# Retention and expert block: early projections in the expert banks by pairs of tiles, rotary sums partly on GpSimd, and another last expert group

**Profiler page.** One profiled execution on the slowest core, in us unless ns is written; L12 is line 12 of the kernel. 1 busy time (PEld: TensorE's weight loads), 2 busy tenths in 40 slices (PEclk: granted clock), 3 DMA queues, 4 the chain that ended last, 5 costly groups with the idle time before them and its releaser, 6 DMA issues.

```text
span 152.0 us, 3283 instructions
## 1 busy us (share of the span) xinstructions
PE 137.3 (90%) x1230; PEld 103.8 (68%) x1230; DVE 101.0 (66%) x277; ACT 84.1 (55%) x146; POOL 47.5 (31%) x68
## 2 busy tenths in 40 slices
PE   5699879766899999999999999999999989999980
PEld 5599768645787887986858678666567646575630
DVE  2677999865697497682999869639924846445311
ACT  3258919331375678878493745638296357761220
POOL 5346999027360072540005552207030300000000
PEclk9999999999999999999999999999999999999998
DMA  4999300000000000004920194100007800011002
GB/s 160 359 326 314 137 2 0 0 4 4 0 0 0 6 0 4 0 2 106 357 98 6 51 325 180 55 19 0 4 4 294 317 10 0 6 41 30 0 0 69
DMA packets 7924, 12.51 MB, mean 82 GB/s; under 512 B 1202, under 2 KB 5452, under 8 KB 7908
## 3 DMA queue, kind: packets, MB, share of 16 engines
q1 hardware_dynamic: 7492, 11.77, 22.9%
q10 hardware_dynamic: 416, 0.52, 1.0%
HBM read 11.20 MB, written 1.10 MB: 81 GB/s over the span
## 4 chain that ended last, share of the span: by engine, by line
PE 59%; DVE 15%; POOL 8%; DMA 6%; ACT 5%; issue 4%; POOLq 1%; DVEq 0%; ACTq 0%
PE bY L1127 15%; PE bA L1042 5%; PE bU L968 5%; PE bU L970 4%; PE bU L969 4%; PE bA L1012 3%; PE bA L1036 3%; DMA CB<-scratch 3%; PE bM L1061 3%; PE bM L1052 2%; POOL RS L309 2%; PE bY L960 2%; DMA X<-x 2%; DVE SC L674 2%; PE bA L968 2%
## 5 line engine op out<-in xcount | busy, mean ns | idle before, releaser
L451 ACT ACTIVATE HB<-bU,UB 128x512 f32<-128x512 f32 x36 | 24.5, 687 | 22.4 <-PE bU L970 19.9
L1127 PE MATMUL bY<-HG,DW 128*128 128x512 f32 x64 | 32.9, 598 | 0.0
L968 PE MATMUL bU<-XH,UWH 128*128 128x512 f32 x36 | 22.5, 625 | 0.0
L795 DVE TENSOR_TENSOR HG<-CB,HB 128x512 f32<-128x512 f32 x24 | 15.9, 683 | 4.4 <-ACT HB L451 2.1
L314 POOL TENSOR_SCALAR MS<-SS 128x8 f32<-128x8 f32 x8 | 1.6, 198 | 40.6 <-DVE SS L693 40.5
L970 PE MATMUL bU<-XH,UWL 128*128 128x512 f32 x36 | 14.2, 395 | 0.0
L969 PE MATMUL bU<-XL,UWH 128*128 128x512 f32 x36 | 14.1, 392 | 0.0
L968 PE MATMUL bA<-WH,XH 128*128 128x256 f32 x44 | 13.6, 309 | 0.1
L316 POOL TENSOR_TENSOR RR<-MS,NHALF 128x8 f32<-128x8 f32 x8 | 13.1, 1638 | 0.7
L1127 PEld LDWEIGHTS bY<-HG,DW 128*128 128x128 f32 x64 | 11.2, 189 | 2.2 <-issue 0.5
L969 PE MATMUL bA<-WL,XH 128*128 128x256 f32 x44 | 12.3, 279 | 0.0
(11 more groups left out here) (124 smaller groups left out, 304.5 us busy)
## 6 DMA issues: line engine op xcount, KB each, us to landing
CB<-scratch SPq DMA_DIRECT2D x12, 512.0 KB, 6.3
ROT<-rotary_tables SPq DMA_DIRECT2D x4, 512.0 KB, 6.3
out<-OUT SPq DMA_DIRECT2D x8, 128.0 KB, 2.5
X<-x SPq DMA_DIRECT2D x7, 128.0 KB, 4.5
UW<-upw SPq DMA_DIRECT2D x1, 576.0 KB, 6.3
DW<-dnw SPq DMA_DIRECT2D x1, 576.0 KB, 6.3
W<-wqkvg ACTq DMA_DIRECT2D x1, 384.0 KB, 5.2
X<-x ACTq DMA_DIRECT2D x1, 128.0 KB, 2.5
```

The lines of the kernel that those rows point to most:

```text
L451: act.activation(HB[:, k, :], bU[(g * (E + 1) + k) % 2][:, :], ACT.Silu, bias=UB[:, e:e + 1]).then_inc(hid.sem, 1)
L795: dve.tensor_tensor(HG[:, k % RING, :], src, HB[:, k, :], ALU.mult).then_inc(gated.sem, 1)
L968: pe.matmul(out_, ah, bh, start=start, stop=False)
L1127: pe.matmul(bY[:, :], DW[:, e * P:(e + 1) * P], HB[:, 0, :] if k == 0 else HG[:, k % RING, :], start=(k == 0), stop=(k == E)).then_inc(dow ...
```

**Old kernel.**

| what | value |
| --- | --- |
| time, median of 3 runs | 153.08 us (152.72 to 153.85) |
| the profiled execution: its time, its span | 153.79 us, 152.0 us |
| TensorE products (PE) | busy 137.3 us, 90% |
| TensorE weight loads (PEld) | busy 103.8 us, 68% |
| VectorE (DVE) | busy 101.0 us, 66% |
| ScalarE (ACT) | busy 84.1 us, 55% |
| GpSimd (POOL) | busy 47.5 us, 31% |
| mean granted TensorE clock | 0.996 |
| DMA | 12.51 MB |
| chain that ended last | PE 59%, DVE 15%, POOL 8%, DMA 6%, ACT 5%, issue 4% |

**Reference program.**

```python
x = x + retention(layernorm(x))      # x: (2, 1024, 128) f32
x = x + experts(layernorm(x))
# retention: 4 heads, dk 32, dv 64
q, k = rotary(x @ Wq.T), rotary(x @ Wk.T);  v = x @ Wv.T;  g = x @ Wg.T
o = (q @ k.T * dk**-0.5 * decay_mask) @ v
out = (o * rsqrt(mean(o * o) + EPS) * g_norm_w * silu(g)) @ Wo.T
# experts: 8 routed (top 2 by softmax, weights normalized to sum 1) and one shared, hidden 128
y = sum_e comb[:, e] * (silu(x @ up_w[e] + up_b[e]) @ down_w[e] + down_b[e]) + shared(x)
```

**Change tried.**

1. **Banks by a table.** Each pair's projections, transposes, state and output projection write the bank that `PLACE` names: bU, bY, or the old one (`OWN`). Most steps of the first three groups go to bU and bY.
2. **Finer first steps.** x and the rotary tables are loaded by chunk, W in two parts on two queues, and the first normalization, its transposes and its high and low parts go by pair; 13 of 23 keep-busy products are gone, all those behind the first transposes. QKR, V, SG and QKT have four slots for two. The rotary tables have six.
3. **GpSimd** takes the sum of the two rotary parts (`rotate`) for the first four pairs, and the low part of two thirds of W; it no longer builds the selector. The scaling and epsilon of the output's norm move into WOG and a 65th column of SQ, which drops a GpSimd step for each pair.
4. **Second normalization** of groups 0 and 1 goes from ScalarE (`x2_norm`) to VectorE (`normalize2`).
5. **Last group.** No `spread_comb`, no gating of HB, no last transpose: `down_last` has tokens on the output's partitions (HB stationary, DW moving, 36 products of 128 columns), and VectorE adds each expert's result times its weight (`mix`), 32 multiply-adds, to X and the shared part. The two halves of the last store go on their own.
6. **Order.** All queues are laid out anew; the experts of group 0 start later among the attention steps.

```diff
+PLACE = {
+    ("out_t", 0, 0): "U1", ("proj_out", 0, 0): "U1", ("kv", 0, 0): "Y", ("x2_t", 0, 0): "Y", ("proj_qk", 0, 1): "U0",
...
+OWN = {"x1_t": "M", "proj_qk": "A0", "proj_v": "A1", "proj_g": "A2", "qk_t": "A3", "kv": "M", "out_t": "M", "proj_out": "M", "x2_t": "M"}
...
+        def place(step, g, p):
+            return banks[PLACE.get((step, g, p), OWN[step])]
...
+            load_first_x(sp, 0)
+            sp.dma_start(W[:, QK:], wqkvg[:, QK:]).then_inc(ld_w[1].sem, 16)
+            load_x(sp, 1)
             load_rotary(0)
...
             def rms(g, p):
                 n = pair(g, p)
                 pool.wait_ge(ss.sem, ss.at(g, p))
-                pool.tensor_scalar(MS[:, n], SS[:, n], 1.0 / DV, EPS, ALU.mult, ALU.add).then_inc(ms.sem, 1)
-                pool.wait_ge(ms.sem, ms.at(g, p))
-                pool.tensor_tensor(RR[:, pair(g, p)], MS[:, pair(g, p)], NHALF[:, 0:2 * H], ALU.pow).then_inc(rr.sem, 1)
+                pool.tensor_tensor(RR[:, n], SS[:, n], NHALF[:, 0:2 * H], ALU.pow).then_inc(rr.sem, 1)
...
             pe.wait_ge(idn.sem, 1)
             keep_busy(10)
-            x1_t(0)
-            keep_busy(8)
+            x1_t(0, 0)
+            x1_t(0, 1)
             proj_qk(0, 0)
             proj_g(0, 0)
+            after(xl1, 0, 1)
             proj_qk(0, 1)
+            proj_g(0, 1)
             proj_v(0, 0)
...
-            keep_busy(2)
...
-            keep_busy(3)
...
+            def down_last(g, k):
+
+                e = expert(k)
+                pe.wait_ge(hid.sem, hid.at(g, k))
+                if k == 0:
+                    pe.wait_ge(outs.sem, outs.at(g - 1))
+                if k == E:
+                    pe.wait_ge(mixed.sem, TILES * 5)
+                elif k > 4:
+                    pe.wait_ge(mixed.sem, TILES * (k - 4))
+                for m in range(TILES):
+                    t = slice(m * P, (m + 1) * P)
+                    if k == 0:
+                        dst, first, final = bY[:, t], m == 0, False
+                    elif k < E:
+                        dst, first, final = bA[:, k % 4, t], m == 0, m == TILES - 1
+                    else:
+                        dst, first, final = bA[:, m // 2, t], m % 2 == 0, m % 2 == 1
+                    last = pe.matmul(dst, HB[:, k, t], DW[:, e * P:(e + 1) * P], start=first, stop=final)
+                    if k == E and m == 1:
+                        last.then_inc(last_half.sem, 1)
+                last.then_inc(down.sem, 1)
...
+            def base(g):
+
+                dve.wait_ge(biased.sem, 1)
+                dve.wait_ge(yt.sem, yt.at(g - 1))
+                dve.tensor_tensor(YS[:, :], bY[:, :], X[:, g * GC:(g + 1) * GC], ALU.add).then_inc(based.sem, 1)
+
+            def mix(g, k):
...
+                for m in range(TILES):
+                    t = slice(m * P, (m + 1) * P)
+                    if k > 1:
+                        dve.wait_ge(mixed.sem, TILES * (k - 2) + m + 1)
...
+                    src = bA[:, m // 2 if k == E else k % 4, t]
+                    dst = OUT[:, g % 2, m, :] if k == E else YS[:, t]
+                    done = dve.scalar_tensor_tensor(out=dst, in0=src, scalar=CMB[:, m, k - 1:k], in1=YS[:, t], op0=ALU.mult,
+                                                    op1=ALU.add)
...
-            spread_comb(8)
-            down_proj(3, 6)
-            down_proj(3, 7)
-            down_proj(3, 8)
-            y_t(3)
+            down_last(3, 7)
+            down_last(3, 8)
```

More of the change, by code:

```diff
@@ L204, in before, with slot, back @@
             return (g, 0) if p else (g - 1, 1)
[L206 to L212, removed]
+        banks = {"A0": bA[:, 0, :], "A1": bA[:, 1, :], "A2": bA[:, 2, :], "A3": bA[:, 3, :], "M": bM[:, :], "U0": bU[0][:, :],
+                 "U1": bU[1][:, :], "Y": bY[:, :]}
+        def place(step, g, p):
+            return banks[PLACE.get((step, g, p), OWN[step])]
+        def slot(g, p):
+            return pair(g, p) % SLOTS
+        def back(g, p, d):
+            return divmod(pair(g, p) - d, 2)
         def expert(k):
@@ L389, in _, with x1_norm @@
         def _(act):
-            load_x(act, 0, 1)
-            act.dma_start(W[:, :], wqkvg).then_inc(ld_w.sem, 16)
+            load_first_x(act, 1)
+            act.dma_start(W[:, 0:QK], wqkvg[:, 0:QK]).then_inc(ld_w[0].sem, 16)
             act.wait_ge(nhalf.sem, 1)
             act.activation(WARM[:, :], NHALF[:, 0:1], ACT.Silu)
[L396 to L401, removed]
+            def x1_norm(g, p):
+                act.wait_ge(nm1.sem, pair(g, p) - NORM1 + 1)
+                for b in range(2):
+                    t = g * TILES + 2 * p + b
+                    last = act.activation(XN1[:, g % 2, (2 * p + b) * P:(2 * p + b + 1) * P], X[:, t * P:(t + 1) * P],
+                                          ACT.Identity, bias=NM1[:, t:t + 1], scale=RS1[:, t:t + 1])
@@ L441, in x2_hi @@
                 act.wait_ge(t4.sem, t4.at(g, p))
-                act.copy(XH2[:, g % 2, two(p)], bM[:, 0:2 * P]).then_inc(xh2.sem, 1)
+                act.copy(XH2[:, g % 2, two(p)], place("x2_t", g, p)[:, 0:2 * P]).then_inc(xh2.sem, 1)
             def hidden(g, k):
@@ L521, in _ @@
+            values(2, 0)
+            transposed_out(0, 1)
+            squares(1, 0)
+            x2_hi(0, 0)
+            values(2, 1)
+            qk_sb(2, 1)
+            x1_hi(3, 0)
+            x1_hi(3, 1)
+            gates(3, 0)
             x2_hi(0, 1)
-            qk_sb(2, 0)
-            gates(2, 0)
+            squares(1, 1)
             transposed_out(1, 0)
+            qk_sb(3, 0)
+            values(3, 0)
+            exps(0)
+            transposed_out(1, 1)
             hidden(0, 0)
-            x1_hi(3)
@@ L546, in _ @@
-            qk_sb(2, 1)
-            x2_hi(1, 1)
-            values(3, 0)
-            gates(3, 0)
-            qk_sb(3, 0)
+            gates(3, 1)
+            hidden(0, 2)
+            x2_hi(1, 0)
+            hidden(0, 3)
+            values(3, 1)
+            squares(2, 1)
+            x2_hi(1, 1)
+            qk_sb(3, 1)
+            transposed_out(2, 0)
+            hidden(0, 4)
+            exps(1)
+            transposed_out(2, 1)
+            squares(3, 0)
+            hidden(0, 5)
+            hidden(0, 6)
@@ L551, in _ @@
+            x2_norm(2, 0)
+            hidden(0, 7)
+            comb_rows(1)
+            comb_sb(1)
+            hidden(0, 8)
+            x2_norm(2, 1)
+            x2_hi(2, 0)
             hidden(1, 0)
+            transposed_out(3, 0)
+            squares(3, 1)
             hidden(1, 1)
-            exps(1)
-            squares(2, 1)
+            x2_hi(2, 1)
             hidden(1, 2)
-            transposed_out(2, 0)
+            x2_norm(3, 0)
+            sums(0)
+            transposed_out(3, 1)
@@ L606, in _ @@
             hidden(3, 8)
-            sums(3)
         @block.vector
@@ L719, in stats2, with normalize2 @@
                 last.then_inc(mv2.sem, 1)
+            def normalize2(g, p):
+                dve.wait_ge(rs2.sem, rs2.at(g, p))
+                for b in range(2):
+                    t = g * TILES + 2 * p + b
+                    last = dve.tensor_scalar(XN2[:, g % 2, (2 * p + b) * P:(2 * p + b + 1) * P], X[:, t * P:(t + 1) * P],
+                                             MV2[:, t, 0:1], RS2[:, t:t + 1], ALU.subtract, ALU.mult)
+                last.then_inc(xn2.sem, 1)
             def x2_bias(g, p):
@@ new lines, in _ @@
+            stats1(2, 0)
+            x1_lo(1, 1)
+            state(0, 0)
+            stats1(2, 1)
+            rotary(1, 0)
+            masked(0, 0)
+            rotary(1, 1)
+            state(0, 1)
+            x1_bias(2, 0)
+            x1_bias(2, 1)
+            stats1(3, 0)
+            stats1(3, 1)
+            mean_squares(0, 0)
+            gate_out(0, 0)
+            low_biases()
+            x1_bias(3, 0)
+            x1_lo(2, 0)
+            state(1, 0)
+            masked(0, 1)
@@ L840, in _ @@
+            rotary(2, 0)
+            x1_lo(2, 1)
+            rotate(2, 0)
+            x1_bias(3, 1)
+            mean_squares(0, 1)
+            gate_out(0, 1)
+            rotary(2, 1)
             add_attention(0, 0)
+            masked(1, 0)
             stats2(0, 0)
-            state(1, 0)
-            x2_bias(0, 0)
-            gate_out(0, 1)
-            mean_squares(0, 1)
-            masked(1, 0)
-            x2_lo(0, 0)
-            gate_out(1, 0)
+            rotate(2, 1)
+            state(1, 1)
@@ L849, in _ @@
+            normalize2(0, 0)
             mean_squares(1, 0)
             add_attention(0, 1)
+            x2_lo(0, 0)
             stats2(0, 1)
-            rotary(2, 0)
-            x2_bias(0, 1)
-            rotate(2, 0)
-            state(1, 1)
-            rotary(2, 1)
+            gate_out(1, 0)
+            state(2, 0)
+            x1_lo(3, 0)
+            x1_lo(3, 1)
+            normalize2(0, 1)
+            masked(1, 1)
+            state(2, 1)
+            rotary(3, 0)
             x2_lo(0, 1)
```

(261 more changed lines are left out.)

724 lines of the change are left out of this document (297 added, 427 removed), and 11 rows, old and new, of the table PLACE.

**Estimate beforehand.** The prediction took TensorE, busy for 90% of the span, as the bound, with holes at both ends. From 153.1 us it took 7 us at the start and 2.3 us at the end: 143.8 us, between 139.5 and 150.0.

**After the run.** Run time went down by 7.0%.

The changed kernel takes 142.41 us (141.72 to 142.96, four runs) against 152.9 us in the same session: ratio 0.930, 95% interval 0.924 to 0.936, or 10.5 us. The profiled execution took 142.45 us with a span of 140.7 us.

A forecast was written before the change was run, and what follows sets the result against it.

The forecast's parts named there:

- 7 us at the start: Start up to 40 us: fewer keep-busy products, earlier first projection and filled waits sum to 9.9 us, taken as 7 for overlap.
- Half of the 5.2 us open between 20 and 40 us closes: TensorE's open time from 20 to 40 us: projections in bU and bY and rotary sums on GpSimd close half of 5.2 us.
- 13 keep-busy products are worth about 4.8 us, part of it in waits.: Start: removing 13 of 23 keep-busy products is worth about 4.8 us, part of it lying in waits that stay.
- The first projection comes 2 to 3 us forward.: Start: loads, normalization and splits by pair bring the first projection forward by 2 to 3 us.
- The last group gives 2.3 us.: End: spreads and the old way out go, short additions and narrower products come; net gain 2.3 us.
- the strongest argument for the other side: Last group: 32 multiply-adds at up to 0.344 us, 11 us, help make VectorE the limit; 156 us, slower by over 1% given 0.06.
- the way out behind the last product: End: copy, transposes and last sum, 2.0 us, replaced by two short additions of about 0.6 us.
- the narrower products: Last group: 36 products of 128 columns for nine of 512, with more weight loads, cost about 1 us.
- The start's gain reaches the end, as the middle is full.: Middle: it is full of work that stays, so the start's gain, taken as 7 us, should reach the end.
- VectorE as the limit, with orders that fit badly: Attention stage and last group: full VectorE and badly fitting queue orders could eat everything, 156 us; slower by over 1% given 0.06.

**Why the prediction was right, and which of its steps were not.**

**What was forecast.** 143.8 us, as 153.1 less 7 us at the start and 2.3 us at the end; measured 142.4 us. Direction, the two places and the sum held. The parts of the 7 us did not: the keep-busy products, its largest part, were worth nothing when dropped alone, and the waits between 20 and 40 us gave nearly twice their part. That the 7 us came close to the 7.6 us by which TensorE is ahead at 40 us is luck.

**Main cause.** The largest part of the gain of 10.5 us comes from TensorE's waits inside the early attention steps, which now hold projections of later pairs. Between a pair's scores and its gated output all four banks of bA are taken; before, every projection but one pair's wrote bA and had to stand behind. The changed kernel writes them to the expert banks, which the experts do not use before 48 us, and lays out all queues for it. By 40 us it has issued 18 of 24 projections instead of 10 (0.70 us each), and TensorE is 7.6 us of work ahead, 2.8 us of it at 20 us and 4.8 us from 20 to 40 us, although the third pair's scores start only 0.8 us sooner; the fourth's start 5.6 us sooner. That placement carries time was shown by undoing a piece of it: with four projections (2.8 us of products) and the steps that read them held until one pair's gated output was out, all work and banks the same, the changed kernel took 146.6 us, 3.3 to 4.2 us more. That banks are not enough was shown too: six projections moved to the expert banks in the kernel before, with the other queues as they were, made it 3.0% slower.

**"Half of the 5.2 us open between 20 and 40 us closes", 2.6 us.** The right mechanism, mis-sized. TensorE was busy for 14.8 of these 20 us before and for 19.6 us after, so 4.8 of the 5.2 us closed. And the lead also comes from 15 to 20 us and from what before were fillers, where real work now lies.

**"13 keep-busy products are worth about 4.8 us, part of it in waits."** This step failed. Without them, and nothing else changed, the kernel before was 0.7% slower (1.004 to 1.010), not faster. Eight of them stood for 2.93 us in front of the first projection, but its input was ready only 1.2 us before it began, and the rest lay in waits. What they bought was the rate: without them the first projections began 1.0 us earlier, but their products came every 0.21 us instead of 0.12 us, and the fourth projection was done 0.6 us later. A row's duration was read as its price, without asking when the next step's input was there.

**"The first projection comes 2 to 3 us forward."** True as said, 9.4 us against 11.4 us, and worth little. In the changed kernel TensorE waits 1.3 and 1.5 us around its first transposes, the granted clock is 0.50 from 9 to 12 us, and its first twelve products come every 0.214 us instead of 0.117 us, until 12.1 us. By 14.3 us it has done five projections and the kernel before four: of the 2 us, one projection of 0.70 us is left. On the two levels of the clock, 1.2 and 2.4 GHz, the trace agrees with what the Trainium skill, TensorE: Matmul & The Clock Gate, section What's actually happening, states: a gate passes full or half rate by how busy the engine has been. Four keep-busy products in the hole between the transposes brought the clock to 1.00 in all four executions and left the median at 142.25 us against 142.41 us. The two profiled spans are 0.6 us apart (140.1 and 140.7 us), so the slow head costs the changed kernel between nothing and some 0.8 us, which these runs do not settle.

**"The last group gives 2.3 us."** Held. Put alone into the kernel before, it gave 1.9 us (ratio 0.981 to 0.994), and between the traces of the two kernels it is 2.6 us. That its 32 multiply-adds on VectorE could cost 11 us, the strongest argument for the other side, did not come about: they overlap to 0.26 us each and keep up with TensorE. Two of its terms were mis-sized and nearly cancel: the way out behind the last product was to shrink from 2.0 to 0.6 us and shrank from 2.1 to 1.2 us, and the narrower products were to add about 1 us and add, with their bias, 0.7 us. From the third group's y transposes to the end of the last product TensorE takes 13.05 us before, with four up-projections and 1.87 us of spreads, and 12.55 us after, with five (0.70 us more) and no spreads.

**"The start's gain reaches the end, as the middle is full."** Held, by the sum of the two traces: about 7.6 us of lead at 40 us and 2.6 us at the end (17.9 us with four up-projections left, against 16.0 us with five) make 10.2 of the 11.3 us between the spans (152.0 and 140.7 us).

**VectorE as the limit, with orders that fit badly.** It did not happen in the changed kernel, but it is a real danger of such a change. The kernel before with its six projections moved came out at 158 us: VectorE was no sooner at the next rotary sum, TensorE stood for 3.0 us, and then ran at half clock for a while.

**What stays open.** How much of the gain is GpSimd's share: with the four rotary sums back on VectorE the kernel took 144.5 us, ratio 0.940 (0.931 to 0.948) against 0.930 (0.924 to 0.936), so by an estimate from the intervals anything from none to about 3 us. What the finer loads and first steps, the four slots of the buffers, the norm folded into the weights, and the second normalization on VectorE give was not measured by itself.

**What to carry to other kernels.**

Ask of a hole on the bounding engine what could fill it and which bank or buffer forbids that, and count the work issued by a given time, keep-busy work left out: it tells a lead that busy shares and the milestones of the chain hide. Lay out all in-order queues anew together when moving work into holes, for what is moved forward leaves a hole where it was: six projections moved alone made the kernel 3.0% slower. Take a filler's price from the time when the next step's input was ready, and ask what the clock does without it. Before calling an engine's last piece in the chain its last work, look at its timeline: the chain can leave it earlier.

**What the runs showed of the hardware.**

A hole need not be long to cost the clock. In the changed kernel two waits of 1.3 and 1.5 us around two transposes came ahead of twelve products at half rate, with a granted clock of 0.50 from 9 to 12 us; behind the hole of 3.0 us in the kernel before with six projections moved to the expert banks, sixteen scores took 1.39 us instead of 0.73 us. Nor does such a hole always cost it: one of the changed kernel's four executions had a mean granted clock of 1.000, and in the changed kernel with four projections held back, waits of 0.33 and 1.25 us at the same place were followed by products 0.117 us apart.

The row of the granted clock can read 1.00 where products come at half rate, as it does from 10 to 13.7 us in the kernel before without its later keep-busy products (0.21 us apart). The spacing of equal products is the surer sign.

Some of VectorE's steps stretch beside GpSimd's. Two normalizations of a tile each, from the changed kernel's first group, VectorE's timeline:

```profile
6.44 0.60 DVE L683 TENSOR_SCALAR XN<-X,MV,RS 128x128 f32<-128x128 f32 x2
7.43 1.54 DVE L683 TENSOR_SCALAR XN<-X,MV,RS 128x128 f32<-128x128 f32 x2 [0.40 <-POOL RS L348]
```

and what GpSimd did beside the second:

```profile
7.37 1.26 POOL L385 TENSOR_TENSOR WL<-W,WH 128x512 fp32r<-128x512 f32 x1
```

Two such steps take 0.60 us with nothing larger than GpSimd's 128x2 steps beside them, and 1.54 us beside the subtraction, ending 0.34 us after it. In the kernel before, the sum of the two rotary parts does the same beside a product of GpSimd's; VectorE twice, then GpSimd:

```profile
25.56 1.58 DVE L666 TENSOR_TENSOR QKR<-RA,RB 128x512 f32<-128x512 f32 x1
...
28.44 0.69 DVE L666 TENSOR_TENSOR QKR<-RA,RB 128x512 f32<-128x512 f32 x1
```

```profile
25.55 1.04 POOL L323 TENSOR_TENSOR OG<-OGR,RR 128x512 f32<-128x512 f32 x1
```

Not every step stretches: the changed kernel's second rotary parts, which read PSUM, take 0.74 us at 15.09 us beside a subtraction of GpSimd's of 2.65 us, as they do elsewhere. The Trainium skill, GPSIMD Engine Reference, section Specifications, says that GpSimd's SBUF interfaces are shared with VectorE, and contended by VectorE's instructions in a 2-port mode or with two SBUF inputs. The trace agrees for the rotary sum, which has two such inputs (1.58 us against 0.69 us); in which mode the normalizations run it does not show. So a step given to GpSimd (1.29 us for a rotary sum, 0.69 us on VectorE) need not be free for VectorE: in the changed kernel four normalizations took 2.16 us beside GpSimd's scaling of WO and its first rotary sum, where four took 1.11 us in the kernel before.
